# Middle units of an octonion feed-forward split 128, 128 and 85, the 85 with tokens stationary

## What was changed

The chunks become 128, 128 and 85 hidden units. The first two stay as they were, in full 128 columns. For the 85, gate and up weights lie side by side in `wl` (86 + 86 columns, one of each a zero): a unit L has 128 tokens stationary and moves 172 weight columns, so that it makes gate and up at once, with tokens on the partitions. There are four L a group (2 halves Y by 2 tiles of 128 tokens) for the four G and U of the third chunk. Adds, silu and product of L work on 128 partitions. A unit H then turns h by 8 fp32 transposes, and ScalarE copies it to `hx`. The down projection takes the chunks in the order 0, 2, 1. The order of the units, and the programs of ScalarE and VectorE, are written out by hand. In the words of the order a plus is a second half, a star the lags of F, and a prime the group before.

```diff
-    CH = -(-HB // NC)
-    WIDE = tuple(len(range(c, HB, NC)) for c in range(NC))
+    REST = HB - 2 * P
+    WIDE = (P, P, REST)
+    LEFT = REST + REST % 2
+    PAIR = 2 * LEFT
...
-    units += [("G", 0, 2, 0), ("U", 0, 2, 0), ("G", 0, 2, 1), ("U", 0, 2, 1), ("F", 1)]
-    for g in range(1, G):
-        for c in range(NC):
-            units += [("G", g, c, 0)]
...
+    STEADY = ("+U10' G01 +U11' G00 U01 +G01 L00 +G00 U00 +U01 L01 +L00 L10 +U00 L11 +L01 N0 +L10 G11 X0 +L11 +N0 +G11 H0 H1 "
+              "F' G10 *F' X1 N1 +G10 U10 U11 +N1")
...
-        wg = sb("wg", [P, NC, NS, P], F16)
-        wu = sb("wu", [P, NC, NS, P], F16)
+        wg = sb("wg", [P, 2, NS, P], F16)
+        wu = sb("wu", [P, 2, NS, P], F16)
+        wl = sb("wl", [P, NS, 2, LEFT], F16)
...
+            def left(n, u, which):
+
+                _, g, Y, t = u
+                seen = set()
+                for i, (s, slot, form) in enumerate((UP_SPECTRAL, UP_TERMS)[which][Y]):
+                    for level in range(2):
+                        last = nc.tensor.matmul(acc[:, bank[n], s // 2, T * (s % 2):T * (s % 2) + PAIR], xop[:, g % 2, form, level, P * t:P * (t + 1)],
+                                                wl[:, slot, :, :].rearrange("p k e -> p (k e)"), start=which == 0 and s // 2 not in seen,
+                                                stop=i % 4 == 3 and level == 1, skip_group_check=which == 1)
+                        seen.add(s // 2)
+                last.then_inc((spec_mm, term_mm)[which], 1)
+
+            def turn(u):
+
+                _, g, Y = u
+                for t in range(NT):
+                    v = ("L", g, Y, t)
+                    pe.wait_ge(left_done, left_no[v] + 1)
+                    for i in range(4):
+                        last = nc.tensor.transpose(acc[0:LEFT, bank[place[u]], i // 2, T * (i % 2) + P * t:T * (i % 2) + P * (t + 1)],
+                                                   left_h(v)[:, i, :], ident[:, :])
+                last.then_inc(turn_mm, 1)
...
-            def down(n, u, which, chunks=range(NC), banks=(0, 1), spots=range(4)):
+            def down(n, u, which, chunks=CHUNKS, banks=(0, 1), spots=range(4)):
...
+            def left_silu(u):
+                m = h_no[u[1], 2, u[2]]
+                gates, h = left_sums(u, 0), left_h(u)
+                act.wait_ge(term_mm, prod_no[u] + 1)
+                if m >= 4:
+                    act.wait_ge(h_free, m - 3)
...
+                    nc.scalar.activation(h, gates, ACT.Silu, scale=gsc[:, :]).then_inc(left_silu_done, 1)
+
+            def turned(u):
+
+                m = h_no[u[1], 2, u[2]]
+                act.wait_ge(turn_mm, turn_no[u] + 1)
+                nc.scalar.activation(hx[0:LEFT, m % 4, :, :], bank_pair(place[u], LEFT).rearrange("p b (i t) -> p (b i) t", t=T), ACT.Copy).then_inc(turn_done, 1)
...
+            def left_product(u):
+                h = left_h(u)
+                dve.wait_ge(left_silu_done, left_no[u] + 1)
+                nc.vector.scalar_tensor_tensor(h, h, (hsc, nhsc)[u[2]][:, :], left_sums(u, 1), ALU.mult, ALU.mult).then_inc(left_done, 1)
...
-            for u, m in u_no.items():
-                if m == LAST:
-                    break
-                _, g, c, Y = u
+            for u in h_units[0:LAST]:
+                g, c, Y = hidden(u)
+                m = h_no[g, c, Y]
...
-                pool.wait_ge(h_done, m + 1)
+                if u[0] == "U":
+                    pool.wait_ge(h_done, u_no[u] + 1)
+                else:
+                    pool.wait_ge(turn_done, turn_no[u] + 1)
```

More of the change, by code:

```diff
@@ L105, in rank @@
         return {u: i for i, u in enumerate(u for u in units if u[0] in kinds and is_direct(u) in direct)}
-    prod_no = rank("GUN")
-    sums_no = rank("GUN", (False,))
-    quad_no = rank("GUNX", (False,))
+    ends = [u for u in units[:OPEN] if u[0] in "GU"] + [u for part, u in sequence if part == "second"] + [("N", G - 1, 0), ("N", G - 1, 1)]
+    prod_no = {u: i for i, u in enumerate(ends)}
+    sums_no = rank("GULN", (False,))
+    quad_no = rank("GULNX", (False,))
     x_no, f_no, t_no = rank("X"), rank("F"), rank("T")
@@ new lines, in octonion_ffn_attention_kernel @@
+    h_no = {hidden(u): m for m, u in enumerate(h_units)}
+    LAST = len(h_units) - 1
+    LAST_UNIT = h_units[LAST]
+    CHUNKS = (0, 2, 1)
+    begins = {}
+    for part, u in sequence:
+        if u[0] in "GUL":
+            begins.setdefault((part, u[0], min(u[1], 1), u[2] if u[0] in "GU" else 2), u)
+    first_of = {g: next(u for u in units if u[0] in "GUL" and u[1] == g) for g in range(1, G)}
+    first_down = next(u for u in units if u[0] == "N")
+    last_read = {g: max((prod_no[u] for u in units if u[0] in "GUL" and u[1] == g), default=None) for g in range(G)}
@@ L122, in octonion_ffn_attention_kernel @@
+    halves, free_after = {}, {(G - 1, 1): []}
     spare = [(i, None) for i in range(8)]
     for u in units:
-        if u[0] == "U" and u[3] == 0 and u[1:3] != (G - 1, NC - 1):
+        if u[0] in "UH" and hidden(u)[0:2] not in halves and hidden(u)[0:2] != (G - 1, 1):
             two = sorted(spare[:2])
             spare = spare[2:]
-            halves[u[1:3]] = tuple(i for i, _ in two)
-            free_after[u[1:3]] = [n for _, n in two if n]
+            halves[hidden(u)[0:2]] = tuple(i for i, _ in two)
+            free_after[hidden(u)[0:2]] = [n for _, n in two if n]
@@ L148, in octonion_ffn_attention_kernel @@
[L148 to L160, removed]
@@ L161, in octonion_ffn_attention_kernel @@
-    z_at = {}
-    for u in u_no:
-        _, g, c, Y = u
[L164 to L172, removed]
+    power_at = {h_no[0, 1, 0]: 2}
@@ L174, in octonion_ffn_attention_kernel @@
+    power_before = {max(h_no[g - 2, 2, 0], h_no[g - 2, 2, 1]) + 1: g for g in range(3, G)}
+    dot_at = {h_no[g - 1, 2, 0]: g for g in range(2, G)}
     ctx = ExitStack()
@@ L344, in _ @@
                     k = NT * g + t
-                    if t == 1 and g + 3 < G:
+                    if t == 1 and 0 < g < G - 3:
                         load_x(g + 3)
@@ L500, in total @@
                 pe.wait_ge(abs_done[m], 4 if m == 0 else 1)
-                nc.tensor.matmul(acc[:, bank[place[u]], 0, P - 4:P], ones[:, :], asum[:, m, :], start=True, stop=True).then_inc(total_mm, 1)
-            def down(n, u, which, chunks=range(NC), banks=(0, 1), spots=range(4)):
+                if m == 1:
+                    pe.wait_ge(silu_done, 1)
+                nc.tensor.matmul(acc[:, bank[place[u]], 0, 0:4], ones[:, :], asum[:, m, :], start=True, stop=True).then_inc(total_mm, 1)
+            def down(n, u, which, chunks=CHUNKS, banks=(0, 1), spots=range(4)):
                 _, g, t = u
@@ new lines, in first_half @@
+            def first_half(u):
+                kind, n = u[0], place[u]
+                if kind in "GULHN":
+                    take_banks(u)
+                if kind in "GUL":
+                    if opens("first", u):
+                        sums_ready(u)
+                    if u == first_of.get(u[1]):
+                        pe.wait_ge(x_ready, 2 * u[1] + 2)
+                    if kind == "L":
+                        left(n, u, 0)
+                    else:
+                        gate_up(n, u, 0)
+                elif kind == "H":
+                    turn(u)
+                elif kind == "N":
+                    if u == first_down:
+                        pe.wait_ge(slots_done, len(slots_no))
+                        pe.wait_ge(eights_done, eights_no["T", 2, 2] + 1)
+                    down(n, u, 0)
+                elif kind == "X":
+                    x_unit(u)
+                elif kind == "F":
+                    spectrum(u)
@@ new lines, in _ @@
+            for part, u in sequence:
+                if part == "first":
+                    first_half(u)
+                elif part == "second":
+                    second_half(u)
+                else:
+                    lags(u)
+            a, b = ("N", G - 1, 0), ("N", G - 1, 1)
+            take_banks(a)
+            down(place[a], a, 0, CHUNKS[0:2])
+            take_banks(b)
+            pe.wait_ge(tail_ready, NT)
+            down(place[b], b, 0, CHUNKS[0:1])
+            down(place[a], a, 0, CHUNKS[2:3])
@@ L640, in _ @@
+            down(place[b], b, 0, CHUNKS[1:3])
+            second_half(a)
+            take_banks(("R",))
+            pe.wait_ge(flag_sum, 1)
+            nc.tensor.matmul(acc[:, bank[place["R",]], 0, 0:1], ones[:, :], fs[:, :], start=True, stop=True).then_inc(flag_mm, 1)
+            second_half(b, (1,))
+            down(place[b], b, 1, spots=(1,))
+            down(place[b], b, 1, spots=(0,))
         @block.scalar
@@ L771, in eights @@
                     if m < 2:
-                        dst = src = (wg, wu)[m][:, c, slot:slot + count, 0:WIDE[c]]
+                        dst = src = slots(m, c)[:, slot:slot + count, :]
                     else:
@@ new lines, in _, with second_group @@
+            h_high(0, 1, 0)
```

(352 more changed lines are left out.)

497 lines of the change are left out of this document (192 added, 305 removed).

## The program it belongs to

```
xn   = layernorm(x)
gate = oct_ternary_linear(xn, w_gate)      # w: 8 x 341 x 128, each component times each, signs by the octonion table
up   = oct_ternary_linear(xn, w_up)
h    = silu(gate) * up
out  = oct_ternary_linear(h, w_down)       # w: 8 x 128 x 341
y    = x + autocorrelation_block(xn) + out
```

## Baseline

| | |
|---|---|
| time, median of 3 | 585.69 us |
| profiled execution: span | 583.7 us |
| TensorE matmul busy | 575.8 us (99%) |
| VectorE busy | 499.2 us (86%) |
| ScalarE busy | 377.0 us (65%) |
| GpSimd busy | 466.8 us (80%) |
| chain that ended last | PE 86%, POOL 8%, issue 5%, DVE 1% |
| granted TensorE clock | full in all 40 slices |

### One profiled run, no edit

One profiled execution on the slowest core, in us unless ns is written; L12 is line 12 of the kernel. 1 busy time (PEld: TensorE's weight loads), 2 busy tenths in 40 slices (PEclk: granted clock), 3 DMA queues, 4 the chain that ended last, 5 costly groups with the idle time before them and its releaser, 6 DMA issues.

```text
span 583.7 us, 16440 instructions
## 1 busy us (share of the span) xinstructions
PE 575.8 (99%) x6724; PEld 538.7 (92%) x6724; DVE 499.2 (86%) x1211; ACT 377.0 (65%) x580; POOL 466.8 (80%) x336
## 2 busy tenths in 40 slices
PE   7999999999999999999999999999999999999998
PEld 7999998899989998999989998999989999999997
DVE  4987999798997989988997989988997989968765
ACT  6688995574688465954588565964678555544441
POOL 4418479999699896998699896998789896997940
PEclk9999999999999999999999999999999999999999
DMA  9410220002310122002210222002120102002022
GB/s 254 130 69 1 73 74 2 1 2 74 109 37 3 73 75 73 2 3 73 99 48 1 74 72 76 3 2 74 73 74 2 65 9 75 2 2 74 2 74 75
DMA packets 10508, 30.68 MB, mean 53 GB/s; under 512 B 928, under 2 KB 4288, under 8 KB 10432
## 3 DMA queue, kind: packets, MB, share of 16 engines
q1 hardware_dynamic: 10432, 29.62, 15.0%
HBM read 21.23 MB, written 8.39 MB: 51 GB/s over the span
## 4 chain that ended last, share of the span: by engine, by line
PE 86%; POOL 8%; issue 5%; DVE 1%; ACT 0%; POOLq 0%; DVEq 0%
PE acc L518 29%; PE acc L412 24%; PE acc L405 24%; PE acc L438 4%; POOL hop L1519 2%; PE acc L455 2%; POOL hs L1510 1%; PE acc L447 1%; POOL hs L1505 1%; POOL hs L1509 1%; POOL hop L1516 1%; PE acc L493 1%; PE acc L468 1%; POOL hs L1504 0%; PE acc L476 0%
## 5 line engine op out<-in xcount | busy, mean ns | idle before, releaser
L518 PE MATMUL acc<-wd,hop 114*128 114x128 f16 (+1 forms) x2944 | 171.1, 219 | 0.7 <-POOL hop L1519 0.6
L518 PEld LDWEIGHTS acc<-wd,hop 114*128 114x128 f16 (+1 forms) x2944 | 167.5, 98 | 1.9 <-POOL hop L1519 0.8
L795 ACT ACTIVATE pk<-acc 114x512 f32<-114x512 f32 (+1 forms) x120 | 70.8, 590 | 93.8 <-PE acc L405 54.3
L1504 POOL TENSOR_TENSOR hs<-hx 114x512 f32<-114x512 f32 x47 | 60.1, 1279 | 59.0 <-DVE hx L1216 55.7
L1519 POOL TENSOR_TENSOR hop<-hs,hop 114x1024 f16<-114x1024 f32 x46 | 98.4, 2138 | 3.2 <-ACT hop L853 3.2
L1516 POOL TENSOR_TENSOR hop<-hx,hop 114x1024 f16<-114x1024 f32 x46 | 98.5, 2141 | 1.3 <-ACT hop L842 1.3
L1114 DVE TENSOR_TENSOR bd<-acc,pk 114x256 f32<-114x256 f32 (+1 forms) x104 | 43.6, 419 | 53.9 <-ACT pk L795 53.8
L412 PE MATMUL acc<-xop,wu 128*128 128x256 f16 x704 | 84.1, 273 | 0.1
L405 PE MATMUL acc<-xop,wg 128*128 128x256 f16 x704 | 84.1, 273 | 0.1
L405 PE MATMUL acc<-xop,wu 128*128 128x256 f16 x704 | 84.1, 273 | 0.0
L412 PE MATMUL acc<-xop,wg 128*128 128x256 f16 x704 | 84.0, 273 | 0.0
(11 more groups left out here) (186 smaller groups left out, 944.0 us busy)
## 6 DMA issues: line engine op xcount, KB each, us to landing
xr<-in_x SPq DMA_DIRECT2D x16, 512.0 KB, 4.3
zx<-in_x SPq DMA_DIRECT2D x16, 512.0 KB, 3.5
out_y<-zx SPq DMA_DIRECT2D x15, 512.0 KB, 2.6
hop<-in_w_down SPq DMA_DIRECT2D x1, 1364.0 KB, 15.1
hop<-in_w_gate SPq DMA_DIRECT2D x2, 672.0 KB, 7.8
hop<-in_w_up SPq DMA_DIRECT2D x1, 1344.0 KB
out_y<-zx SPq DMA_DIRECT2D x1, 256.0 KB, 2.8
out_y<-zx SPq DMA_DIRECT2D x2, 128.0 KB, 2.1
```

The costliest lines, as they stand in the source:

```text
L518: last = nc.tensor.matmul(dst, operand(g, c, t, form, level), wd[0:WIDE[c], slot, c, :], start=which == 0 and c == 0 and s // 2 not in see ...
L795: nc.scalar.activation(pk[0:rows, q % 2, :, :], pair[:, :, T:2 * T], ACT.Copy, scale=XS if u[0] == "X" else 1.0).then_inc(copied, 1)
L1504: nc.gpsimd.tensor_tensor(hs[:, 4:8:2, :], h[:, 0:4:2, :], h[:, 1:4:2, :], ALU.add)
```

## Expected

The prediction took TensorE to bound the kernel: 4.5 us removed less 2.0 us added a group, net 2.5, 20 us over 8 groups, about 565.7 us; with a small stall 566.0 us, 8 in 10 within 562.0 to 573.0.

## Timing with the edit

The kernel now needs 2.3% less time.

The kernel takes 572.19 us (571.62 to 572.72, 4 executions), against 585.67 us for the kernel before on the same chip. The ratio is 0.977, with a 95% interval of 0.9756 to 0.9784: 13.5 us less. The forecast was 566.0 us, with a range of 562 to 573.

The account below looks back on a forecast made before the run.

Parts of the forecast that it names:

- the only limit: Steady stretch: TensorE bounds the kernel, busy 71.99 of 72 us, so time comes from TensorE work taken away.
- 128 matmuls a group that fall from 256 to 172 moving columns: Last third of the middle units: 109 ns falls to about 74 ns a matmul, 4.5 us less a group.
- 16 transposes to turn h: TensorE work added in each group: fp32 transposes at 0.12 us each, 2.0 us a group.
- The down projections: TensorE's down projections: they keep their count and moving columns, so no change in time.
- The gain of a group: Each group of 256 tokens: 4.5 us removed less 2.0 us added, net 2.5 us.
- the tight one: GpSimd in each group: about 59 us of a 63.8 us period, 5 us of slack; it stays under.
- VectorE's load: VectorE, same units: 32 narrower butterfly adds and four short products for two long; load falls a little.
- the multiplication by eight: Whole kernel: the net 2.5 us a group gives 20 us over 8 groups, so about 565.7 us.
- a small stall: GpSimd's reduced slack in strict order: an allowance that moves the forecast from about 565.7 to 566.0 us.
- a wait of 3 us in each group: Turned block's path: TensorE waits for a bank or GpSimd, gain gone, about 589 us; chance of slower 0.05.

## Review

### Why the prediction was right, and which term it lacked

What it said of the steady stretch holds. It took TensorE as the only limit, and counted 128 matmuls a group that fall from 256 to 172 moving columns, from 109 to about 74 ns, less 16 transposes to turn h. Measured: 109 and 74 ns. The main cause of the measured outcome is this width: with the same units, order and transposes, but the 85 columns of gate and of up padded with zeros so that 256 move, the kernel took 606.1 us (one execution) and a group 67.8 us; with 172 it takes 572.2 and 63.3 us. The width alone gives 34 us, and without it the new arrangement costs 20 us more than the old one, of which 128 transposes at 109 ns are 14. The down projections cost what they did, 5.36 us for 96 matmuls against 5.37, as it said.

The Trainium skill ("TensorE: Matmul & The Clock Gate", section "Wait — 56ns, not 53.3ns?") gives the start-to-start time of matmuls at full clock as the moving columns over 2.4 GHz plus some 2.5 ns. The trace agrees: an estimate by that rule gives 74.2 ns for 172 columns, and it shows 1.19 / 16 = 74.

The gain of a group was sized at 2.5 us and came out at 3.0. The transposes were charged with 0.12 us each, from a piece of 0.98 us for eight that carried a short start-up besides; the same chain has eight in 0.87 us at 321 us, and the new ones take 0.109 each. That makes 2.7 us. The other 0.3 are start-ups that are gone: the old group has a piece of 0.98 us in place of 0.87 and one of 1.92 in place of 1.75.

GpSimd was called the tight one, at about 59 us of a period of 63.8, and expected to hold. It did, at 58.2 of 63.3, with no wait of TensorE for it in the steady part. VectorE's load fell as argued, from 58.9 to 55.1 us a group, and ScalarE's stayed at 45.

The step that failed is the multiplication by eight, with "a small stall" of 0.3 us for the whole kernel. It priced all of the kernel as steady. By the work taken away and added, the gain should have been 1024 * 35 ns less 128 * 109 ns = 21.9 us, and 13.5 were measured, because the first 175 us gave back 8 to 9:

- about 2.2 us at the start. The 85 rows of the third chunk are now a load of their own, 340 KB ahead of the first half of the rest of 512 KB, where 20 KB went ahead of 672 before. The transposes of the gate weights wait until 11.9 us for it, and began at 9.9 before. With that load cut in two, the first matmuls on gate weights started 1.1 us sooner and the time fell by 2.4 us, the rest of it clock. The other 1.4 us of their late start stayed.
- 3.0 us in five short waits from 84 to 112 us, where the first units with tokens stationary run while ScalarE still prepares weights and is busy for 27 of 28 us. No run removed these.
- 2.4 us at 168 us, behind a copy of ScalarE that the new written-out order put after an operation that waits for GpSimd. With only this copy moved forward 1.4 us of the wait went, and the kernel took 569.6 us.
- 1.7 us for one stretch at the 1.2 GHz level behind that wait, in the profiled execution; the changed kernel's four executions had a mean granted clock of 0.997 or 0.994, and the kernel before had 1.0.

These come to 9.3 us, against 8.4 missing. As the start-ups that are gone, about 0.3 us a group, add some 2 us to what was to be had, the account closes to about 1 or 2 us only.

With the load cut and the copy moved, the kernel took 567.8 us, 17.9 us under the kernel before. So 4.4 us, about half of what was missing, are shown to go with these two edits, the clock's share with them; what makes the clock fall in one execution and not in another stays open.

That the range held owes something to luck. 572.2 us is 0.8 us from its upper edge of 573. The forecast of 566.0 us had taken the gain of a group 0.5 us too small, and that made up for a part of the 8 to 9 us that it had no term for. The way in which the prediction thought the change might lose, a wait of 3 us in each group on the longer path through the turned block (about 589 us), does not occur in the steady part at all. TensorE waits for the product of that path only in the first two groups, for 0.4 to 0.8 us at a time, and for 0.2 us in the last.

### What to carry to other kernels

Where TensorE is the limit and the weight load hides, a matmul costs its moving columns (here 56, 74 and 109 ns for 128, 172 and 256): put the operand that doesn't fill a tile on the moving side, and weigh the turning back (here 14 us) against the columns saved (36 us). A gain worked out in the steady stretch has to be checked against the stretches where set-up work shares the engines, and a new order of the work on one engine against every operation in it that waits for a slow neighbour. A short wait of TensorE can cost nearly double when its clock falls behind it: here 2.4 us of wait and 1.7 us of slow clock.

### What the runs showed of the hardware

- The clock's fall is not fixed by the wait ahead of it. Behind a wait of 2.43 us at 168 us the changed kernel's clock fell to 0.50, and behind one of 2.41 us at the same place in the kernel with the split load it stayed full. Behind a wait of 2.67 us at 12 us the kernel with the copy moved had 0.66 from 10 to 15 us, and the changed kernel had 1.00 there behind 2.76 us. The four slow stretches in the traces of these kernels, two of them in the one with 256 columns, all stand behind a wait of 2.1 to 2.7 us; none follows the waits of 1.0 us. In times: the kernel with the split load took 568.9 us in two executions with a mean granted clock of 1.0 and 570.65 in two with 0.997. The kernel before had 1.0 in its executions and a spread of 0.2 us; the changed one spreads over 1.1 us. The Trainium skill ("TensorE: Matmul & The Clock Gate", section "What's actually happening") says of the first matmuls of a kernel that how many of them run slow differs between runs of the same kernel. These runs show the same of slow stretches later in a kernel.
- GpSimd's passes took the same time on 85, 114 and 128 partitions: 1.27 to 1.29 us for 512 elements, 2.13 to 2.14 us for 1024.
- An fp32 transpose took 109 ns with 86 stationary columns as with 128, the pace of 256 fp16 columns.
